# Output projection begun earlier, context product and norms in 32 columns

## The diff under test

Four things are changed. The context product writes 32 columns with each matmul instead of 64, so it is issued as eight matmuls instead of four; the norms likewise. The norms are taken out of the projections and put behind the context product of a given step. The output projection starts in step 5 of the last pair instead of step 8, with nine items inside the attention instead of seven; the first two items run up to pair 13 first and take their last two pieces later. Its second weights are loaded in pair 10 instead of pair 13. The down projection starts when all but the last two hidden blocks of w3 are ternary, and waits for the rest before it uses them.

```diff
+    TAIL = {}
+    def put_tail(s, t):
+        TAIL[t] = new_item(*s)
+        ENDS[t].append(TAIL[t])
-    def fill(base, seq, inside, steps):
+    def fill(base, seq, inside, steps, behind):
+        at = [base]
+        def reach(t):
+            while at[0] < t:
+                if at[0] - base in behind:
+                    put_tail(behind[at[0] - base], at[0])
+                at[0] += 1
...
-        inside = {(("k", P, 2), 10): ("n", P, 0), (("k", P, 3), 10): ("n", P, 1)}
+        behind = {10: ("n", P, 0), 12: ("n", P, 1)}
         if g < NSG:
-            inside[(("v", g, vt), 26)] = ("n", P, 2)
-            inside[(("v", g, vt + 1), 22)] = ("n", P, 3)
-            inside[(("v", g, vt + 2), 26)] = ("m", P, 0)
-            fill(p * SPP, qk + [("v", g, vt + j) for j in range(VT // 2)], inside, SPP)
+            behind[14], behind[15] = ("n", P, 2), ("n", P, 3)
+            inside = {(("v", g, vt + 2), 27): ("m", P, 0)}
+            fill(p * SPP, qk + [("v", g, vt + j) for j in range(VT // 2)], inside, SPP, behind)
...
-    O_IN = 7
-    for u in range(OC * LT):
-        item = new_item("o", u // LT, u % LT)
-        if u < O_IN:
-            for m in range(DT):
-                place(item, m, base + 8 + (u * DT + m) // 10)
+    O_IN = 9
+    o_items = [new_item("o", u // LT, u % LT) for u in range(OC * LT)]
+    o_order = ([(u, m) for u in range(2) for m in range(DT - 2)] + [(u, m) for u in range(2) for m in (DT - 2, DT - 1)]
+               + [(u, m) for u in range(2, O_IN) for m in range(DT)])
+    for i, (u, m) in enumerate(o_order):
+        place(o_items[u], m, base + 5 + i // 10)
...
                 elif kind == "n":
-                    ins = e.matmul(ps[m * 64:m * 64 + 64, :], bones, sq[m][:, (b % 2) * 512:(b % 2) * 512 + 512],
-                                   start=True, stop=True)
+                    for h in range(2):
+                        r = m * 64 + h * 32
+                        ins = e.matmul(ps[r:r + 32, :], bones[:, h * 32:h * 32 + 32],
+                                       sq[m][:, (b % 2) * 512:(b % 2) * 512 + 512], start=True, stop=True)
...
                 for h in range(2):
-                    c = (kt * 2 + pl) * 128 + h * 64
-                    e.matmul(psc[h * 64:h * 64 + 64, off:512], V[g % 2][:, c:c + 64],
-                             expb[t % 2][:, h * 1024 + at:h * 1024 + at + 512 - off],
-                             start=(kt == 0), stop=(kt == 4 * qb + 3))
+                    for i in range(2):
+                        r = h * 64 + i * 32
+                        c = (kt * 2 + pl) * 128 + r
+                        e.matmul(psc[r:r + 32, off:512], V[g % 2][:, c:c + 32],
+                                 expb[t % 2][:, h * 1024 + at:h * 1024 + at + 512 - off],
+                                 start=(kt == 0), stop=(kt == 4 * qb + 3))
...
             context(t)
+            if t in TAIL:
+                run_item(TAIL[t], 0, NMM["n"])
...
             elif n == 0:
-                e.wait_ge(v_q3, NP)
+                e.wait_ge(v_q3, NP - 8)
...
+                        if n == 0 and ht == HT - 2:
+                            e.wait_ge(v_q3, NP)
...
-            if p == 13 and i in (1, 3, 5, 7):
-                wo_load(1, i // 2)
+            if p == 10 and i in (1, 6, 11, 16):
+                wo_load(1, i // 5)
```

More of the change, by code:

```diff
@@ L279, in fill @@
         for s in seq:
+            reach(base + k * steps // tot)
             item = new_item(*s)
             for m in range(NMM[s[0]]):
+                reach(base + k * steps // tot)
                 place(item, m, base + k * steps // tot)
@@ L289, in fill @@
                     k += NMM[kind] * COST[kind]
+        reach(base + steps)
     for p in range(NPR - 1):
@@ L294, in build_nc @@
         qk = [("q", P, 0), ("q", P, 1), ("k", P, 0), ("k", P, 1), ("q", P, 2), ("q", P, 3), ("k", P, 2), ("k", P, 3)]
-        inside = {(("k", P, 2), 10): ("n", P, 0), (("k", P, 3), 10): ("n", P, 1)}
+        behind = {10: ("n", P, 0), 12: ("n", P, 1)}
         if g < NSG:
-            inside[(("v", g, vt), 26)] = ("n", P, 2)
-            inside[(("v", g, vt + 1), 22)] = ("n", P, 3)
-            inside[(("v", g, vt + 2), 26)] = ("m", P, 0)
-            fill(p * SPP, qk + [("v", g, vt + j) for j in range(VT // 2)], inside, SPP)
-        else:
[L303 to L307, removed]
+            behind[14], behind[15] = ("n", P, 2), ("n", P, 3)
+            inside = {(("v", g, vt + 2), 27): ("m", P, 0)}
+            fill(p * SPP, qk + [("v", g, vt + j) for j in range(VT // 2)], inside, SPP, behind)
+        else:
+            fill(p * SPP, qk, {}, 13, behind)
+            put_tail(("n", P, 2), p * SPP + 15)
+            put_tail(("n", P, 3), p * SPP + 16)
             place(new_item("m", P, 0), 0, p * SPP + 18)
```

## What the kernel has to compute

```python
xn = layernorm(x)                       # x: (8, 2048, 2048) float32
q, k, v = xn @ wq.T + bq, xn @ wk.T + bk, xn @ wv.T + bv   # 32 heads of 64
q, k = apply_rope(q), apply_rope(k)
attn = softmax(where(causal, q @ k.T / 8, -inf))
s = (attn @ v) @ wo.T + bo
Q = lambda w: clip(round(w / (mean(abs(w)) + 1e-8)), -1, 1)
hidden = sigmoid(xn @ Q(w1).T) * (xn @ Q(w2).T)            # 5632 wide
out = x + s * silu(hidden @ Q(w3).T)
```

## Baseline

| | |
|---|---|
| median of 3 runs | 3375.58 us (3374.69 to 3515.91) |
| profiled execution | 3372.55 us, span 3370.7 us (slowest core) |
| PE busy | 3238.1 us, 96% of the span, 18550 instructions |
| PE weight loads | 1456.4 us, 43%, 18852 instructions |
| DVE, ACT, POOL busy | 45%, 27%, 7% |
| chain that ended last | PE 87%, DMA 4%, issue 3%, DVE 2%, ACT 2% |
| L804 (context) and L813 (row sums) in that chain | 4% and 2% of the span |
| granted TensorE clock, 1260 to 1300 us | 0.56 of full speed |

### One profiled run, no edit

One profiled execution on the slowest core, in us unless ns is written; L12 is line 12 of the kernel. 1 busy time (PEld: TensorE's weight loads), 2 busy tenths in 40 slices (PEclk: granted clock), 3 DMA queues, 4 the chain that ended last, 5 costly groups with the idle time before them and its releaser, 6 DMA issues.

```text
span 3370.7 us, 50733 instructions; the slowest of 8 cores (3347.4 to 3370.7 us)
## 1 busy us (share of the span) xinstructions
PE 3238.1 (96%) x18550; PEld 1456.4 (43%) x18852; DVE 1504.7 (45%) x1816; ACT 904.2 (27%) x1189; POOL 239.1 (7%) x277
## 2 busy tenths in 40 slices
PE   4899999999999978999999999999999999999999
PEld 3434444444444422444444444444444444444444
DVE  6445455555554542224555555455555545451111
ACT  3356665566666554000000000000000000000000
POOL 1111111111111110000000000000000001110000
PEclk9789999999999997999999999999999999999999
DMA  8466657656565672324554445344444447674443
GB/s 220 100 154 160 161 152 166 169 158 159 156 163 150 170 195 69 75 56 175 175 173 169 169 169 170 128 132 137 132 134 134 137 135 231 226 222 148 146 149 120
DMA packets 260787, 517.82 MB, mean 154 GB/s; under 512 B 120512, under 2 KB 154944, under 8 KB 239552
## 3 DMA queue, kind: packets, MB, share of 16 engines
q1 hardware_dynamic: 128160, 391.32, 36.3%
q0 software_dynamic: 25488, 58.21, 9.5%
q10 hardware_dynamic: 106896, 65.03, 6.8%
HBM read 459.91 MB, written 56.10 MB: 153 GB/s over the span
## 4 chain that ended last, share of the span: by engine, by line
PE 87%; DMA 4%; issue 3%; DVE 2%; ACT 2%; SPq 1%; POOL 1%; DVEq 0%; ACTq 0%; POOLq 0%
PE px L850 36%; PE po L870 17%; PE ring L729 12%; PE ring L751 6%; PE sc L782 4%; PE ring L734 4%; PE psc L804 4%; PE psc L813 2%; DMA gch<-w 2%; DMA bvb<-bv 1%; ACT expb L634 1%; SPq L417 1%; POOL sq L1166 1%; DMA qs<-qe 1%; PE po L881 1%
## 5 line engine op out<-in xcount | busy, mean ns | idle before, releaser
L850 PE MATMUL px<-XNT,wb 128*128 128x512 bf16 x5519 | 1210.1, 379 | 7.2 <-DVE small L1117 1.2
L850 PEld LDWEIGHTS px<-XNT,wb 128*128 128x128 bf16 x5632 | 551.0, 98 | 665.7 <-issue 1.7
L634 ACT ACTIVATE expb<-sc,small 128x1024 bf16<-128x1024 f32 (+2 forms) x640 | 595.7, 982 | 433.6 <-PE sc L782 416.3
L729 PE MATMUL ring<-XNT,Wqk 128*128 128x512 bf16 x1939 | 483.9, 390 | 14.7 <-issue 7.9
L659 ACT ACTIVATE sgb<-px 128x512 f32<-128x512 f32 x176 | 105.1, 597 | 1307.7 <-PE px L850 1307.7
L1103 DVE TENSOR_TENSOR hidb<-sgb,px 128x512 bf16<-128x512 f32 x176 | 121.0, 688 | 569.2 <-PE px L850 569.0
L870 PE MATMUL po<-w3a,hch 128*128 128x512 bf16 x1380 | 304.3, 380 | 5.3 <-DVE w3a L1012 3.8
L729 PEld LDWEIGHTS ring<-XNT,Wqk 128*128 128x128 bf16 x2048 | 185.0, 99 | 281.9 <-issue 120.0
L870 PE MATMUL po<-w3b,hch 128*128 128x512 bf16 x1293 | 283.6, 379 | 1.4
L734 PE MATMUL ring<-Wv,XNT 128*128 128x256 bf16 x2048 | 263.5, 279 | 19.4 <-DVE small L928 7.5
L734 PEld LDWEIGHTS ring<-Wv,XNT 128*128 128x128 bf16 x2048 | 194.4, 100 | 93.0 <-issue 67.7
(11 more groups left out here) (74 smaller groups left out, 1734.1 us busy)
## 6 DMA issues: line engine op xcount, KB each, us to landing
gch<-w SPq DMA_DIRECT2D x176, 512.0 KB, 5.0
stg<-w SPq DMA_DIRECT2D x88, 1024.0 KB, 7.3
g<-w SPq DMA_DIRECT2D x44, 1024.0 KB, 6.3
hch<-hid_sc SPq DMA_DIRECT2D x64, 704.0 KB, 5.1
hid_sc<-hidb ACTq DMA_DIRECT2D x176, 128.0 KB, 3.6
w3s<-w SPq DMA_DIRECT2D x88, 256.0 KB, 4.0
w3s<-w POOLq DMA_DIRECT2D x88, 256.0 KB, 5.5
xs<-x SPq DMA_DIRECT2D x16, 1024.0 KB, 15.2
```

The lines of the kernel that those rows point to most:

```text
L634: e.activation(expb[t % 2][:, h * 1024:h * 1024 + w], sc[h][:, 0:w], AF.Exp, bias=negm[p % 2][:, h:h + 1], scale=0.125).then_inc(a_ex, 1)
L729: ins = e.matmul(ps[:, :], Wqk[a % 2][:, c:c + 128], XNT[:, (b * DT + m) * 512:(b * DT + m) * 512 + 512], start=first, stop=last)
L850: ins = e.matmul(pp[u % 4][:, :], wb[i % 4][:, dt * 128:(dt + 1) * 128], XNT[:, (lb * DT + dt) * 512:(lb * DT + dt) * 512 + 512], start=(d ...
```

## On the chip

The kernel now needs 1.3% less time.

The changed kernel took 3330.69 us (median), the kernel before 3375.27 us: a ratio of 0.9868 with a 95% interval of 0.9846 to 0.989, so 44.6 us faster.

What follows compares the result with a forecast made beforehand. The prediction took TensorE, busy 96% of the span, to bound the kernel; 30 (context) + 12 (norms) + 5 (output projection) + 3 (down projection) = 50 us off 3375 gave 3325 us, range 3302 to 3355 us.

Steps and rivals of the forecast that it cites:

- the place: TensorE's instruction stream, mostly in the attention stage, where the prediction put the whole change.
- the largest term: Attention steps: context product in 32 columns loses its border to the row sums; 30 us saved over about 300 of 320 steps.
- a border between tile widths: On TensorE, going from one tile width to another was claimed to cost about 0.10 us each time.
- Four tiles of 32 columns cost no more than two of 64: Attention's context product: eight 32-column pieces were expected to take no longer than four of 64.
- The rival, that the doubled weight loads are not hidden: Attention steps: doubled 32-column weight loads cost 0.25 us in each of 320, about 3405 us; chance of slower 0.06.
- The norms: Norms in 32 columns behind the context lose two borders each: 58 x 0.2 = 12 us saved.
- "even" for the waits: Norms' bank: the 7.5 us wait goes, but the third norm needs a just-ended value item's bank; counted as no gain.
- The output projection: Last pair: starting three steps earlier moves 32 matmuls, about 7 us, into steps waiting for exponentials; 5 us credited.
- the slow chunk: Output projection's first chunk, 4.05 us for nine matmuls, was expected only to come earlier.
- The down projection: Start of the down projection: its 3.8 us wait for the ternary weights goes; 3 us credited.
- The earlier loads: Output projection's second weights, loaded earlier: claimed to be off the path, with no gain or loss credited.

## Review

### Why the prediction was right, and what was off in it

The prediction said 50 us off, 3325 us; it came to 44.6 us off, 3330.69 us. The direction, the place and the largest term were right; that the sum came so near is partly luck, since two of its errors, 8 us too much for the norms and 8 us too little for the two projections, cancelled.

- **The main cause: a border between tile widths.** The prediction priced it at 0.10 us, from a 64-column norm that held TensorE 0.34 us between full-width matmuls and 0.24 us before a group of its own width, and credited 30 us to the context, whose border to the 32-column row sums goes. With the context in 32 columns as the only change the kernel took 3346.66 us, 28 us less than before. With the context left in 64 columns but its two key blocks taken in turn with their row sums, the same matmuls with two more borders in each step, it took 3440.96 us, 65 us more, and a full step grew by 0.23 us. The Trainium skill, page "TensorEngine Tiling (Array Packing)", section "Key Properties", says that changing the tiling mode, not just the tile, drains TensorE. The traces fit it and give the price here, 0.11 to 0.12 us each time; that a drain takes this time, no run shows by itself.
- **Four tiles of 32 columns cost no more than two of 64: right.** Eight matmuls handed over to the row sums after 0.44 us, where four had needed 0.56 us. The rival, that the doubled weight loads are not hidden (0.25 us a step, a price for which the prediction named no row), did not come.
- **The norms: their borders were sized right, "even" for the waits was wrong.** The norms are small sums of squares of q and k, from which a bound for the exponentials is made. The prediction credited 12 us for their borders; with the norms put back into the projections those matmuls were busy 12.7 us longer. But it set the norms' new waits even with the 7.5 us wait for their PSUM bank that goes, and this step failed. With the norms behind the context that wait fell by 5 us, but TensorE waited longer for VectorE: 22.7 us at the context on the mean of the cores against 14.2, and 3.8 us (up to 8.0) for the bound, which had none. So putting the norms back cost only about 4 us (3334.73 us). In the trace the second norm of a pair, behind step 12, holds up GpSimd's squares, and behind them VectorE's rotation and the SyncE queue, so the copies of the reciprocals for the softmax run into GpSimd's burst of weight loads and VectorE comes late. With the first two norms two steps earlier the context's wait fell to 11.8 us and the kernel ran at 0.9825 of the time before instead of 0.9868. With half the bytes loaded for the weight sums the wait fell as far, 11.3 us (3297.64 us, 0.9804 of the time before, of which these waits explain only a part), which speaks for the late norm and the traffic being needed together. Both of these ran on another chip, on which the change itself was not run, so that this chip waits less by itself is not ruled out.
- **The output projection: right in kind, too small.** Credited were 5 us for starting it three steps earlier, among steps that wait for exponentials. The stretch of the last pair with two more items (32 matmuls) in it took 73.45 us, against 73.99 us with the old start, so about 7.5 us were gained. The first chunk ran at a granted clock of 1.00 instead of 0.50 on the slowest core, 2.33 us for ten matmuls instead of 4.05 us for nine. The prediction had expected the slow chunk merely to come earlier; in the traces it is gone on seven of eight cores.
- **The down projection: right.** The wait of 3.8 us for ternary weights is gone, 3 us were credited. Putting both projections and the loads of the second output weights back cost about 16 us, of which these two account for 11. The earlier loads were taken to be off the path; with them back TensorE waited a few us longer for VectorE and for the value weights (22.7 to 24.0 us at the context, 3.8 to 5.8 us for the bound), and whether the loads cause it is open.

In sum: 28 us from the context, about 4 from the norms and about 16 from the two projections make 48 us, against 44.6 measured on the whole; the difference is within the intervals, which are several us wide for each part.

### What to carry to other kernels

Count the changes of tile width in a loop, not only its columns: groups that share a width belong side by side, and a product may be cut narrower to share the width of its neighbour if as many tiles run at once. When a small operation is moved to make TensorE's stream smoother, follow who waits for its result: here some 13 us of borders were saved, and most of them went into new waits for VectorE. Before moving work into idle steps, look at the granted clock there: filling them can give back the clock as well as the time.

### What the runs showed of the hardware

In this kernel a wait cost more than its length. After waits of 2.07 and 4.33 us in the changed kernel the granted clock was 0.57 in the 4 us after the first of them and 0.61 in the 3.6 us after the second, that is, mostly at the lower of the two levels, 1.2 instead of 2.4 GHz, and behind the first of them 17 value products took 3.54 us where 19 had taken 2.25 us. With half the bytes in the weight sums TensorE waited only 0.69 us at the same place of the pair, and the 17 products took 2.19 us.

Issuing took longer beside other traffic. Eight small copies of 32 KB took SyncE 7.47 us to issue when GpSimd's weight loads began at the same moment, and 5.17 us in the kernel before at the same place of the pair, where the copies began 1.35 us ahead of the loads:

```profile
796.91 5.17 SPq L417 DMA_DIRECT2D rr<-cs  x8
...
798.26 2.20 POOL L1145 DMA_DIRECT2D Wqk<-wqk  x4
```

In two other steps of the changed kernel (742.33 and 818.91 us) the same eight took 4.83 us.
